# Summing scan states by accumulating transposes, with y and its gate turned to tokens on lanes

### What is the reference?

```python
x_and_res = x @ W_in                              # (16, 96, 192) @ (192, 768)
xi, res = jnp.split(x_and_res, 2, axis=-1)        # 384 channels each
xc = silu(causal depthwise conv of xi + conv_b)
delta, Bm, Cm = jnp.split(xc @ W_x, [48, 64], axis=-1)
delta = softplus(delta @ W_dt + b_dt)
dA = einsum('bld,dn->bldn', delta, A)             # 16 states n per channel d
dB_u = einsum('bld,bld,bln->bldn', delta, u, B)
dA_cumsum = exp(reverse cumsum of the shifted dA)
xs = cumsum(dB_u * dA_cumsum, axis=1) / (dA_cumsum + 1e-12)
y = einsum('bldn,bln->bld', xs, C) + u * D        # sum over the 16 states
y = y * silu(res)                                 # the gate, res is z below
h = h + y @ W_out                                 # (384, 192)
```

### Which lines change?

`y_sum` now has tokens on the lanes, in three tiles of 128 tokens with 128 channels each. A step's two states are added to it by six transposes that accumulate in PSUM; the factor of one eighth that the diagonal carried moves into `w_out_sb`, and `diagD` is scaled accordingly and becomes the moving operand. The z projection exchanges its operands, so that z and the gate have tokens on lanes too. After the gate a new job `yt` turns each 128x128 tile back to channels on lanes in a job bank, and ScalarE copies it to SBUF (`yt_out`) for the output projection. In the table the two output projections move to step 4 after the quarter, their additions to step 5.

```diff
--- before.py
+++ after.py
@@ -69,7 +69,8 @@
              cv0=-26, cv1=-25, cv2=-21, tu0=-25, tu1=-24, tu2=-20, us0=-24, us1=-23, us2=-19, x=-18, x_out=-17,
              dt0=-16, dt1=-16, dt2=-16, sp=-15, times_u=-13, later0=-14, later1=-12, later2=-9, edges=-6,
              z0=-14, z1=-13, z2=-13, tz0=-13, tz1=-12, tz2=-12, zs0=-12, zs1=-11, zs2=-11)
-FFN = dict(yg0=-15, yg1=-7, yg2=1, out0=2, out1=3, add0=4, add1=5, spread=6, root_in=7, center=7, gain_in=8, max_in=10,
+FFN = dict(yg0=-15, yg1=-7, yg2=1, yt0=-14, yt1=-6, yt2=2, yt_out0=-13, yt_out1=-5, yt_out2=3,
+           out0=4, out1=4, add0=5, add1=5, spread=6, root_in=7, center=7, gain_in=8, max_in=10,
            scale_in=11, quant_in=12, q1=13, q1_out=14, mean_square=24, scale_out=26, quant_out0=27, quant_out1=28,
            q2a=28, q2b=29, q2_out0=29, q2_out1=30, f2a=30, f2b=31, finish0=31, finish1=32)
 FFN.update(silu=15)
@@ -107,6 +108,7 @@
 
 
 SCALAR_WORK = dict(xn=3, turned=2, tap0=1, tap1=1, tap2=1, tu0=1, tu1=1, tu2=1, tz0=1, tz1=1, tz2=1, x_out=1, sp=6,
+                   yt_out0=1, yt_out1=1, yt_out2=1,
                    quant_in=3, q1_out=2, silu=5, square0=1, square1=1, square2=1, quant_out0=2,
                    quant_out1=1, q2_out0=2, q2_out1=1)
 
@@ -119,7 +121,8 @@
 PE_JOBS = (("turn", (("turn", 0), ("turn", 1))), ("xi0", (("xi", 0),)), ("xi1", (("xi", 1),)), ("xi2", (("xi", 2),)),
            ("z0", (("z", 0),)), ("z1", (("z", 1),)), ("z2", (("z", 2),)), ("x", (("x", 0),)),
            ("cv0", (("cv", 0),)), ("cv1", (("cv", 1),)), ("cv2", (("cv", 2),)),
-           ("dt0", (("dt", 0),)), ("dt1", (("dt", 1),)), ("dt2", (("dt", 2),)), ("out0", (("out", 0),)), ("out1", (("out", 1),)),
+           ("dt0", (("dt", 0),)), ("dt1", (("dt", 1),)), ("dt2", (("dt", 2),)),
+           ("yt0", (("yt", 0),)), ("yt1", (("yt", 1),)), ("yt2", (("yt", 2),)), ("out0", (("out", 0),)), ("out1", (("out", 1),)),
            ("out_part", (("out", 0), ("out", 1))),
            ("q1", (("q1", 0), ("q1", 1))),
            ("gate0", (("gate", 0),)), ("gate1", (("gate", 1),)), ("gate2", (("gate", 2),)),
@@ -128,7 +131,7 @@
 LAST_READ = {"turn0": "turned", "turn1": "turned", "x0": "x_out", "q10": "q1_out", "q11": "q1_out",
              "q20": "q2_out0", "q21": "q2_out0", "q22": "q2_out1", "f20": "finish0", "f21": "finish1"}
 for i in range(NTL):
-    LAST_READ.update({"xi%d" % i: "tap%d" % i, "cv%d" % i: "us%d" % i, "z%d" % i: "zs%d" % i, "dt%d" % i: "sp", "out%d" % i: "add%d" % i,
+    LAST_READ.update({"yt%d" % i: "yt_out%d" % i, "xi%d" % i: "tap%d" % i, "cv%d" % i: "us%d" % i, "z%d" % i: "zs%d" % i, "dt%d" % i: "sp", "out%d" % i: "add%d" % i,
                       "gate%d" % i: "silu", "up%d" % i: "times%d" % i})
 
 JOBS = [("turn", 0, 0), ("turn", 0, 1), ("xi", 0, 0), ("xi", 0, 1), ("xi", 0, 2), ("x", 0, 0), ("dt", 0, 0), ("dt", 0, 1), ("dt", 0, 2)]
@@ -184,7 +187,6 @@
         magic = sb("magic", [128, 2])
         minus_half = sb("minus_half", [128, NTL])
         minus_one = sb("minus_one", [128, NTL])
-        eighth = sb("eighth", [128, 128])
         diagD = sb("diagD", [128, CT, 128])
         diagW = sb("diagW", [128, CT, KW + 1, 128])
         v96 = sb("v96", [F, 8])
@@ -318,6 +320,10 @@
 
         def pair(ap):
             return ap.rearrange("p (e t) -> p e t", e=PAIR)
+
+        def gated(q, i, m):
+
+            return sres[q % 2][:, i, 128 * m:128 * (m + 1)]
 
         values_out, turned_out = bank(4)[:, 0:HEADS * (HD + 1)], bank(4)[0:F, 256:512]
         project_out = bank(5)[:, 0:2 * D]
@@ -741,9 +747,12 @@
                     pe.wait_ge(sem("ld_mix"), 16 * LOADS["mix"])
                 job_left(pe, "turn", q, 1)
                 o_ = begin(kind, q, j)
-                c = 128 * j + (DI if kind == "z" else 0)
+                c = slice(128 * j, 128 * (j + 1))
                 for m in range(2):
-                    ins = mm(o_[:, 0:QT], w_in_sb[:, m, c:c + 128], xnT[:, m, :], m == 0, m == 1)
+                    if kind == "z":
+                        ins = mm(o_[:, 0:DI], xnT[:, m, c], w_in_sb[:, m, DI:2 * DI], m == 0, m == 1)
+                    else:
+                        ins = mm(o_[:, 0:QT], w_in_sb[:, m, c], xnT[:, m, :], m == 0, m == 1)
                 done(ins, kind)
 
             def conv(q, j):
@@ -779,29 +788,38 @@
                 for _ in range(n):
                     mm(bank(0)[:, 0:QT], ident, ident.unsqueeze(1).broadcast_to([128, NTL, 128]), True, True)
 
+            def turn_y(q, m):
+                pe.wait_ge(sem("yg_done"), CT * q + m + 1)
+                o_ = begin("yt", q, m)
+                for i in range(NTL):
+                    ins = pe.transpose(o_[:, 128 * i:128 * (i + 1)], gated(q, i, m), ident)
+                done(ins, "yt")
+
             def out_part(q):
-                pe.wait_ge(sem("yg_done"), CT * q + CT - 1)
+                job_left(pe, "yt", q, CT - 2)
                 for j in range(2):
                     o_ = begin("out", q, j)
                     for k, i in enumerate((2,) if j else (0, 1)):
                         for m in range(CT - 1):
-                            pe.matmul(o_[:, D * k:D * (k + 1)], part(sres, q, m)[:, 128 * i:128 * (i + 1)],
+                            pe.matmul(o_[:, D * k:D * (k + 1)], gated(q, i, m),
                                       w_out_sb[:, m, :], start=k == 0 and m == 0, stop=False, skip_group_check=True)
 
             def out_rest(q, j):
-                pe.wait_ge(sem("yg_done"), CT * (q + 1))
+                job_left(pe, "yt", q, CT - 1)
                 o_ = job_bank("out", q, j)
                 for k, i in enumerate((2,) if j else (0, 1)):
-                    ins = pe.matmul(o_[:, D * k:D * (k + 1)], part(sres, q, CT - 1)[:, 128 * i:128 * (i + 1)],
+                    ins = pe.matmul(o_[:, D * k:D * (k + 1)], gated(q, i, CT - 1),
                                     w_out_sb[:, CT - 1, :], start=False, stop=True, skip_group_check=True)
                 done(ins, "out")
 
             def out_proj(q, j):
-                pe.wait_ge(sem("yg_done"), CT * (q + 1))
+                if q == 0:
+                    pe.wait_ge(sem("w_out_set"), 1)
+                job_left(pe, "yt", q, CT - 1)
                 o_ = begin("out", q, j)
                 for k, i in enumerate((2,) if j else (0, 1)):
                     for m in range(CT):
-                        ins = mm(o_[:, D * k:D * (k + 1)], part(sres, q, m)[:, 128 * i:128 * (i + 1)], w_out_sb[:, m, :],
+                        ins = mm(o_[:, D * k:D * (k + 1)], gated(q, i, m), w_out_sb[:, m, :],
                                  m == 0, m == CT - 1)
                 done(ins, "out")
 
@@ -854,11 +872,16 @@
                 if j == 0:
                     if g:
                         pe.wait_ge(sem("yg_done"), g // BLOCK)
-                    pe.matmul(y_sum, diagD[:, m, :], part(u, q, m), start=True, stop=False, skip_group_check=True)
+                    for i in range(NTL):
+                        t = slice(128 * i, 128 * (i + 1))
+                        pe.matmul(y_sum[:, t], part(u, q, m)[:, t], diagD[:, m, :], start=i == 0, stop=False,
+                                  skip_group_check=True)
                 summed_ready(pe, g)
                 for e in range(PAIR):
-                    ins = pe.matmul(y_sum, eighth[:, :], vR[:, g % VRING, QT * e:QT * (e + 1)], start=False, stop=True,
-                                    skip_group_check=True)
+                    for i in range(NTL):
+                        c = QT * e + 128 * i
+                        ins = pe.matmul(y_sum[:, 128 * i:128 * (i + 1)], vR[:, g % VRING, c:c + 128], ident, start=False,
+                                        stop=True, is_transpose=True, skip_group_check=True)
                 ins.then_inc(sem("y_acc"), 1)
 
             def beside(g):
@@ -877,6 +900,9 @@
                 for m in range(CT):
                     for q in due("dt%d" % m, g):
                         dt_proj(q, m)
+                for m in range(CT):
+                    for q in due("yt%d" % m, g):
+                        turn_y(q, m)
                 for j in range(2):
                     for q in due("out%d" % j, g):
                         if q < LAST:
@@ -1059,6 +1085,12 @@
                 ins.then_inc(sem("g_ready"), 1)
 
 
+            def yt_out(q, m):
+                job_here(act, "yt", q, m)
+                A.activation(sres[q % 2][:, :, 128 * m:128 * (m + 1)],
+                             job_bank("yt", q, m)[:, 0:QT].rearrange("p (i t) -> p i t", i=NTL), ACT.Copy
+                             ).then_inc(sem("left_yt"), 1)
+
             def quant_in(q):
                 act.wait_ge(sem("q1_scale"), q + 1)
                 for b in range(2 if q == LAST else NTL):
@@ -1125,6 +1157,9 @@
                 for q in due("sp", g):
                     for m in range(CT):
                         softplus(q, m)
+                for m in range(CT):
+                    for q in due("yt_out%d" % m, g):
```

(11 more changed lines are left out.)

### What does the profiler show before the change?

One profiled execution on the slowest core, in us unless ns is written; L12 is line 12 of the kernel. 1 busy time (PEld: TensorE's weight loads), 2 busy tenths in 40 slices (PEclk: granted clock), 3 DMA queues, 4 the chain that ended last, 5 costly groups with the idle time before them and its releaser, 6 DMA issues.

```text
span 497.2 us, 5119 instructions
## 1 busy us (share of the span) xinstructions
PE 385.7 (78%) x1500; PEld 217.3 (44%) x1500; DVE 403.8 (81%) x484; ACT 337.9 (68%) x601; POOL 367.0 (74%) x288
## 2 busy tenths in 40 slices
PE   4999899785989659987877699886646775665984
PEld 1336667552545235553443355543323442332653
DVE  2441555459989999799899989999999989889865
ACT  1124453488678867676898868896986696798281
POOL 3005660068889889699989999989889999997911
PEclk9999999798899788997887899987997797798798
DMA  8770000093000136100003550000056100000000
GB/s 317 184 162 1 1 2 2 4 343 165 1 1 1 62 131 255 63 1 4 1 0 128 189 192 1 8 20 0 1 191 237 80 1 25 1 1 0 0 25 24
DMA packets 11611, 35.10 MB, mean 71 GB/s; under 512 B 2384, under 2 KB 6272, under 8 KB 11360
## 3 DMA queue, kind: packets, MB, share of 16 engines
q1 hardware_dynamic: 11184, 33.99, 20.0%
q10 hardware_dynamic: 400, 0.79, 0.5%
HBM read 33.40 MB, written 1.38 MB: 70 GB/s over the span
## 4 chain that ended last, share of the span: by engine, by line
PE 28%; DVE 26%; POOL 25%; issue 14%; ACT 6%; DMA 1%; DVEq 0%; POOLq 0%; ACTq 0%
PE PS L609 18%; DVE PS L1361 12%; POOL big L481 11%; POOL big L487 9%; PE PS L860 5%; DVE big L1376 3%; PE PS L759 2%; DVE big L1370 2%; ACT PS L1047 1%; DVE PS L1367 1%; DVE big L1460 1%; DMA bc<-in_cw_dram 1%; POOL big L525 1%; ACT big L1056 1%; DVE big L1322 1%
## 5 line engine op out<-in xcount | busy, mean ns | idle before, releaser
L860 PE MATMUL PS<-big,eighth 128*128 128x384 f32 x384 | 163.8, 563 | 61.5 <-POOL big L487 60.3
L481 POOL TENSOR_TENSOR big<-big,bc 128x768 f32<-128x768 f32 x96 | 174.6, 1831 | 2.8 <-DMA bc<-bc_rows 2.7
L1361 DVE TENSOR_TENSOR_SCAN PS<-PS,big 128x768 f32<-128x768 f32 x96 | 168.5, 1755 | 7.8 <-ACT PS L1047 5.6
L860 PEld LDWEIGHTS PS<-big,eighth 128*128 128x128 f32 x384 | 79.9, 218 | 131.4 <-POOL big L487 79.8
L1047 ACT ACTIVATE PS<-big,Aneg 128x384 f32<-128x384 f32 x192 | 103.8, 573 | 40.1 <-DVE big L1376 26.3
L487 POOL TENSOR_TENSOR big<-big,bc 128x768 f32<-128x768 f32 x60 | 108.7, 1812 | 27.9 <-DVE big L1370 27.6
L1056 ACT ACTIVATE big<-big,guard,Ahalf 128x380 f32<-128x380 f32 x192 | 122.3, 690 | 0.0
L1370 DVE SCALAR_TENSOR_TENSOR big<-big,PS 128x768 f32<-128x768 f32 x60 | 57.0, 950 | 5.4
L446 POOL TENSOR_TENSOR big<-bc,cst_sb 96x1536 f32<-96x1536 f32 x8 | 22.0, 2752 | 42.6 <-ACT bc L957 32.3
L609 PE MATMUL PS<-big 128*64 128x34 f32 (+3 forms) x400 | 40.6, 278 | 1.5 <-ACT big L1190 1.5
L609 PE MATMUL PS<-big,w_in_sb 96*128 96x384 f32 x96 | 37.2, 528 | 1.5 <-DVE big L1322 0.8
(11 more groups left out here) (165 smaller groups left out, 472.4 us busy)
## 6 DMA issues: line engine op xcount, KB each, us to landing
bc<-bc_rows SPq DMA_DIRECT2D x32, 768.0 KB, 4.1
bc<-in_x_cols_dram SPq DMA_DIRECT2D x3, 512.0 KB, 6.7
bc<-in_x_cols_dram SPq DMA_DIRECT2D x1, 1536.0 KB, 9.0
big<-in_f_in_dram SPq DMA_DIRECT2D x1, 768.0 KB, 11.4
out_dram<-h SPq DMA_DIRECT2D x4, 192.0 KB, 2.0
bc<-in_cw_dram ACTq DMA_DIRECT2D x1, 576.0 KB, 5.8
h<-in_bo_dram SPq DMA_DIRECT2D x3, 192.0 KB, 15.4
w_in_sb<-in_w_in_dram SPq DMA_DIRECT2D x1, 576.0 KB, 15.1
```

Of the source, the lines that this page charges most:

```text
L481: P.tensor_tensor(pair(vR[:, g % VRING]), part(du, q, m).unsqueeze(1).broadcast_to([128, PAIR, QT]), rows_of(g, 0), ALU.mult).then_inc(sem ...
L860: ins = pe.matmul(y_sum, eighth[:, :], vR[:, g % VRING, QT * e:QT * (e + 1)], start=False, stop=True, skip_group_check=True)
L1361: V.tensor_tensor_scan(h_, h_, vR[:, g % VRING], 0.0, ALU.mult, ALU.add).then_inc(sem("scan_done"), 1)
```

### How long did it take before?

| | |
|---|---|
| time, median of 3 runs | 499.66 us (499.45 to 500.16) |
| time of the profiled execution | 499.07 us |
| its span in the profile | 497.2 us |
| TensorE matmuls (PE) busy | 385.7 us (78%) |
| TensorE weight loads (PEld) busy | 217.3 us (44%) |
| VectorE (DVE) busy | 403.8 us (81%) |
| ScalarE (ACT) busy | 337.9 us (68%) |
| GpSimd (POOL) busy | 367.0 us (74%) |
| mean granted TensorE clock | 0.899 |

### Did it help?

The kernel now needs 0.81% more time.

The changed kernel takes 503.19 us (median; 500.84 to 504.43) beside 499.56 us (498.27 to 500.36) for the kernel before. The ratio is 1.0081, with a 95% interval of 1.0059 to 1.0102: slower by 0.8%. The profiled execution took 502.82 us, its span is 501.0 us, and the mean granted TensorE clock fell from 0.899 to 0.805.

The account below looks back on a forecast made before the run. Scan steps were taken to set the pace (VectorE 89.91 us of 95, GpSimd 83.30), leaving TensorE some room. The end's +1.2, 0.4 for each of two backlogs and 1.5 for the quarters made +3.5: 503 us, 498.5 to 508.5.

Parts of the forecast that it names:

- Slower, 503 us, 498.5 to 508.5.: Whole kernel: 503 us, 498.5 to 508.5, with chances of 0.71 for slower, 0.15 for the same, 0.14 for faster.
- A step's summing goes from 0.78 us to about 0.9. That is no gain.: TensorE's sum in each scan step: six transposes for two matmuls, 0.78 to about 0.9 us; 1.3 to 1.4 at low clock.
- A backlog of four steps grows by about 0.4 us.: TensorE's summing matmuls queued ahead of turns ScalarE needs: 5.22 us before, about 0.4 us more, counted for two backlogs.
- New users of the banks and both projections at one later step: 0.5 us for each of three quarters.: Job banks and output projections: may hold up turns of quantised values and ScalarE's next exponentials, 1.5 us for the quarters.
- Twelve copies of 0.57 us on a ScalarE that is 80% busy.: ScalarE: twelve new 128x384 copies, 7 us, on an engine whose exponentials end some of VectorE's waits.
- The end: +1.2 us.: After the last scan: three transposes (0.45), a copy (0.55), two handovers, and a last sum longer by 0.1: +1.2 us.
- The other side: Backlog transposes at 0.15 us, 3.6 for 5.22 us each quarter, copies fit ScalarE's waits: about 494.5 us; faster had 0.14.
- The clock as a rival: Raised in the follow-up runs, not the prediction: lower granted clock (0.805 for 0.899) slows every TensorE job; no chance given.

### Why the time was right and the sum behind it was not

**The main cause.** The change is slower because both output projections of a quarter were moved to step 4 after it, behind the sum of step 3 in TensorE's order, while VectorE's additions of their results stand at step 5. In the last quarter with scans the additions waited 4.16 us for TensorE, which shortly before had stood idle for 4.59 us and then for 2.00 us, waiting for GpSimd; the operands of the projection were ready 2.9 us before the end of the first of these. With the first projection moved to step 3, and nothing else, the changed kernel took 499.27 us instead of 503.19. The three table entries of the change (projections from steps 2 and 3 to step 4, first addition from 4 to 5), put into the kernel before with its old sum, made it 509.32 us. In a kernel with the transposed sum alone, in which nothing turns y back, they made 500.83 us out of 495.31.

**How the measured +3.6 us is made up.** Between the first and the last scan, in one profiled execution of each kernel, the transposed sum brings -2.9 us (356.57 for 359.45), the placement +5.3 (361.90 for 356.57; 2.7 of it in the last quarter) and turning y back, with the exchanged z, +0.4 (362.27 for 361.90). The end, behind the last scan, is unchanged at 30.9 us. By the ratios of whole times it is -3.8, +5.6 and +2.2 us, 4.0 in all: the turning costs more (1.0081 for 1.0036, with intervals that do not meet). What of it lies outside the scans is not settled; with the projections apart the difference was 0.1 us (499.27 and 499.18).

Point by point:

- *"Slower, 503 us, 498.5 to 508.5."* The time was 503.19 us. That the centre met it is luck: two large misses of opposite sign, the gain of the sum and the price of the placement, cancelled.
- *"A step's summing goes from 0.78 us to about 0.9. That is no gain."* This step was wrong. It took the four matmul records in a burst of 1.56 us, and the summing of one step for two of them. The code issues two summing matmuls a step, and the group has 384 records for 96 steps: each float32 matmul leaves two records, so four records are one step. A step's sum therefore went from 1.56 us to 0.82 at the higher clock (from 2.6 to 1.4 at the lower), and the summing between 110 and 460 us from 156.3 to 102.4 us. The transposed sum alone made the kernel 495.31 us, ratio 0.9924. One place where it helps is shown by VectorE's gate in the second quarter, which waited for the sum in the kernel before:

```profile
206.14 0.56 DVE L1382 TENSOR_TENSOR big<-PS,big 128x384 f32<-128x384 f32 x1 [1.43 <-PE PS L860]
```

  After the change the gate there has no wait:

```profile
204.45 0.56 DVE L1417 TENSOR_TENSOR big<-PS,big 128x384 f32<-128x384 f32 x1
```

- *"A backlog of four steps grows by about 0.4 us."* Wrong by the same count: eight records in 5.22 us were two steps, and the change does two steps there in 2.82 us (twelve transposes).
- *"New users of the banks and both projections at one later step: 0.5 us for each of three quarters."* The place was right; the path and the price were not. The prediction named the later step, but had it act through the turned values that ScalarE waits for and its next exponentials, and gave it 1.5 us in all. Measured were 5.3 us between the scans. ScalarE did wait 5.70 us for those values in the last quarter, but VectorE's next scan followed the additions without a wait; what cost the time was the wait of the additions themselves for the projection. The projection stands behind a sum that itself waits for GpSimd. It then ran at a granted clock of 0.61, and its eighteen records took 4.87 us instead of 3.25.
- *"Twelve copies of 0.57 us on a ScalarE that is 80% busy."* ScalarE's busy time grew by 4.5 us (337.9 to 342.4), and the copies took 0.47 to 0.50 us in the rows read. Between the scans turns and copies together cost 0.4 us, by the ratios of whole times 2.2.
- *"The end: +1.2 us."* The way from the gate to the end of both additions grew by 2.0 us (3.8 for 1.8). The turns, the copy and the handovers are 1.1 of it, as forecast; the rest is the last projection, whose six records took 2.22 us instead of 1.24, at a granted clock of 0.61 (476 to 479 us) instead of 1.00 (472 to 474 us before). And the last sum was not 0.1 us longer but 0.67 shorter. The 2.0 us were given back by this shorter sum and by turns of the quantised values that ran at a higher clock (1.28 us). The whole way from the last scan to the end did not change (30.92 and 30.95 us).
- *The other side, "494.5 us".* Its mechanism, a cheaper sum that shortens backlogs, is real: it is the 495.31 us of the transposed sum alone. It was taken for the less likely side, on prices from the same wrong count.
- *The clock as a rival.* The mean granted clock fell from 0.899 to 0.805. The transposed sum alone had 0.821 and was faster, and the changed kernel with extra matmuls had 0.911 and kept the same distance between its first and last scan (362.52 and 362.27 us). So the mean clock does not make the difference between gain and loss. It may still carry a part. By its median the kernel with extra matmuls took 500.79 us (ratio 1.0047 for 1.0081), and in the last quarter the low clock may make up to 2.3 of the 4.16 us, by the lengths of the projection (4.87 for 3.25) and of the sum ahead of it (1.54 for 0.82). No run with this placement had a full clock there. The low clock is itself in part a result of the placement: with the transposed sum alone it was 1.00 from 395 to 407 us, and 0.57 once the projections stood at step 4. How much of the loss is the clock stays open.

### What carries over to other kernels?

Before a burst of a timeline is turned into a price for one instruction, set the count of the group against the loops of the code: 384 records for 96 steps with two matmuls each say that a float32 matmul is two records. When a new stage makes the next one later, look at what stands between them in the engine's program order, above all waits for another engine. Here two waits of TensorE for GpSimd lay in the two steps, and the projection that used to fill one of these gaps lengthened the queue behind it instead and ran at a lower clock. Price such table entries by themselves; here they cost more than the new sum gained.

### What did the runs show of the hardware?

- A float32 matmul with 384 columns and a 128x128 weight took 0.78 us at the higher clock, as two records of about 0.39; a float32 transpose of 128 columns took 0.14 us (six in 0.82), as one record. Three transposes do in 0.41 us what the matmul did in 0.78, 1.9 times as fast, weight loads included. From the start of such a burst to the start of the work behind it, it is 1.30 us before (314.31 to 315.61) and 0.65 after (315.56 to 316.21), twice as fast. The Trainium skill, "TensorE: Matmul & The Clock Gate", section "Terms", calls the transpose mode four times faster for float32; measured in these bursts, whose every transpose has a weight load of its own, it is the 1.9.
- Float32 transposes add up in PSUM onto a sum that ordinary matmuls began (the product with D): the changed kernel forms y for all sixteen states by 576 of them, six a step.
- Less work on TensorE went with a lower granted clock: 0.899 before, 0.821 with the transposed sum alone, 0.911 with matmuls that nobody reads. In quarter 3, with the transposed sum alone, it was 1.00 (395 to 407 us) with the first projection at step 2 and 0.57 with both at step 4, where TensorE had stood idle for 4.94 us.
- Gains upstream are not kept: with the transposed sum alone a lead of 7.23 us over the kernel before fell to 3.58 at one place, where a convolution stood behind a sum that waited for GpSimd and took 4.29 us instead of 2.70.
